# Small bucket first, alternating sort columns and a re-ordered last pass in a two-layer graph network

## Chip, core and metric

One core of a Trainium2 chip runs the whole program. Its engines are TensorE (PE; PEld is its weight load), VectorE (DVE), ScalarE (ACT), GpSimd (POOL) and SyncE (SP), each with its own instruction queue; they meet through semaphores. The metric is device time in microseconds of one execution, taken as the median of several runs.

## What is computed

Two graph layers over 3125 nodes of 256 values and 50000 edges, which come sorted by target. The first weighs each edge by a softmax over the edges of its target, the second has one weight matrix for each of eight edge types. Cut to what matters:

```python
h = jnp.maximum(_layernorm(x), 0.0)
for hd in range(4):                       # layer 0: 4 heads of 64
    z = h @ W[hd].T
    e = leaky_relu((z @ a_src)[src] + (z @ a_dst)[dst], 0.01)
    ex = jnp.exp(e - segment_max(e, dst)[dst])
    alpha = ex / segment_sum(ex, dst)[dst]
    outs.append(segment_sum(alpha[:, None] * z[src], dst))
x = x + concatenate(outs)
h = jnp.maximum(_layernorm(x), 0.0)
xt = einsum('ni,rio->rno', h, weight)     # layer 1: 8 relations
x = x + relu(segment_sum(xt[edge_type, dst], src) + bias)
```

## The kernel before

Nodes are cut into 25 buckets of 128 (`NB`), edges into 416 tiles of 128 (`NT`). For layer 0 the first 24 buckets have 17 tiles each (`T`) and the last one 8 (`TL`). Both layers gather one row per edge by GpSimd, one indirect transfer per tile: from the first table `z_table` (line 417) and, later, from the second table `xt_table` (line 430).

The time has four stretches. First the layer norm, the first table and the counts for sorting; then, from about 64 us, the loop of 25 passes, one per bucket, in which layer 0 is finished and the second table is made; then the second stream of gathers with layer 1; last the output.

In pass b the engines do this, each in the order in which its code is written out:

- GpSimd gathers the bucket's tiles into `G`, which holds two buckets. So it waits with the gathers of bucket b until bucket b - 2 has been summed (`s_agg`).
- VectorE makes `logits` (line 821 on) when the gathers have landed, the one-hot of the next bucket (`bucket_onehot`, line 677) and the turned one-hot of the one after (`bucket_turned`, line 694), multiplies the gathered rows by the weights in three parts (`messages`, line 833) and finishes the bucket (`finish_bucket`, lines 843 to 851) after TensorE's sum. `second_norm` of the bucket before (lines 855 and 856) stands behind the messages.
- ScalarE makes the exponentials (`weigh`, line 1022), the standard deviation (`deviation1`, line 1031), the normalized h (`next_h`, line 1037), and copies what TensorE leaves in its banks: the turned h (`copy_hT1`, line 1043) and the four parts of the second table (`copy_xt`, line 1050). Exponential and square root each need their own table, so a table load stands ahead of each.
- TensorE sums the bucket (`aggregate`, line 1264, two matmul records per tile), makes the scores of the next (line 1251), turns h of the bucket before (`turn_h1`, line 1274) and multiplies it by the eight weight matrices (`layer1_table`, line 1284). SyncE stores the result.

Beside it the loop sorts the edges by source for layer 1. In the first two passes that is ranks: TensorE sums (lines 1157 and 1158), VectorE takes each into `pos` (line 531), 25 in all; `RANK_CUTS` says how many ahead of pass 0, in pass 0 and in pass 1. `places` (lines 537 to 541) turns them into positions. From pass 2 on it is 400 sort columns, 17 or 18 per pass (`columns_of`): per column VectorE makes two one-hots (line 548), ScalarE one row of steps (line 952), TensorE two matmuls (line 1170), through ten slots. A column below 208 is 418 wide, one of the last 192 (`LATE`) 225 wide; the rest of the late columns follows during the second stream.

The second stream starts when the early part of the sort is done and all 25 pieces of the second table are stored:

```python
pool.wait_ge(s_sorted1[0], 1)
pool.wait_ge(s_xtout[0], 16 * (NB // 2 + 1))
pool.wait_ge(s_xtout[1], 16 * (NB // 2))
```

## Time and profile before

| | us |
|---|---|
| median of 3 runs (1192.28 to 1196.39) | 1194.49 |
| the profiled execution, its own time | 1196.96 |
| its span | 1195.1 |
| busy: TensorE, VectorE, ScalarE, GpSimd | 936.1, 849.9, 468.0, 805.9 |
| first stream of gathers, first issue to end of the last | 64.6 to 598.2 |
| second stream, first issue to end of the last | 646.7 to 1166.9 |

The span is what the engines' records cover; the execution's own time has a little around it. A timeline row is a start, the sum of what its instructions took, the engine, the line and operation, the tiles, how many instructions were merged, and in brackets the idle time ahead of them with what ended it. TensorE's clock is given as the granted share of full speed: 1.00 is 2.4 GHz, 0.50 is 1.2 GHz.

### The profile page before, as it was taken

What the parts mean: (1) busy time and instruction counts of PE and PEld (TensorE: products, weight loads), DVE (VectorE), ACT (ScalarE), POOL (GpSimd) and SP (SyncE); (2) the same over time, 40 slices, a digit from 0 to 9 for tenths busy, and PEclk for the clock granted to TensorE, in tenths of its full rate; (3) what the DMA queues carried; (4) which work ended last, traced back from release to release, by engine and by line L of the source; (5) the groups of instructions that cost most, each with busy time, mean ns of one, the idle gap of its engine ahead of it and who ended that gap; (6) DMA issues with size and microseconds to landing.
All of it is one profiled execution on the core that took longest, in us unless ns stands there. A gap on an engine that the chain in (4) does not pass through costs nothing.

```text
span 1195.1 us, 17369 instructions
## 1 busy us (share of the span) xinstructions
PE 936.1 (78%) x4569; PEld 681.1 (57%) x4569; DVE 849.9 (71%) x2414; ACT 468.0 (39%) x979; POOL 805.9 (67%) x852
## 2 busy tenths in 40 slices
PE   7975999999999999999995777766776556565652
PEld 6633677777777777777774444444444334344431
DVE  6656688888988899898873787877875444444434
ACT  3800366776767665665664333333320000000000
POOL 2166677777777777777702777777777777777770
PEclk9956899999999999999998888878877687776766
DMA  5464365665655656565522333333333333333356
GB/s 182 139 204 115 113 196 163 184 193 160 195 184 162 211 163 215 162 182 184 145 80 103 106 105 105 106 105 104 103 104 106 105 105 105 105 105 104 105 94 130
DMA packets 60907, 165.49 MB, mean 138 GB/s; under 512 B 15270, under 2 KB 27654, under 8 KB 57608
## 3 DMA queue, kind: packets, MB, share of 16 engines
q0 software_dynamic: 40528, 112.46, 34.7%
q1 hardware_dynamic: 19720, 51.95, 12.4%
q8 instruction: 33, 0.54, 0.2%
q10 hardware_dynamic: 592, 0.26, 0.1%
q14 instruction: 34, 0.28, 0.1%
HBM read 131.70 MB, written 33.30 MB: 138 GB/s over the span
## 4 chain that ended last, share of the span: by engine, by line
POOL 42%; PE 33%; issue 15%; DVE 4%; DMA 3%; ACT 2%; DVEq 0%; POOLq 0%; ACTq 0%
POOL G L430 31%; POOL G L417 11%; PE bank L1264 11%; PE bank L1284 8%; PE bank L1170 7%; DMA G<-xt_table,idx 2%; PE bank L1325 1%; PE bank L1101 1%; PE bank L1158 1%; ACT hn L979 1%; PE bank L1157 1%; PE bank L1129 1%; DVE scratch L677 1%; DVE G L833 1%; DMA z_table<-U 1%
## 5 line engine op out<-in xcount | busy, mean ns | idle before, releaser
L430 POOL DMA_INDIRECT G<-xt_table,idx x416 | 393.8, 947 | 174.9 <-issue 122.8
L417 POOL DMA_INDIRECT G<-z_table,idx x416 | 399.8, 961 | 136.7 <-issue 127.5
L1325 PE MATMUL bank<-G,scratch 128*128 128x256 f32 x832 | 322.1, 517 | 196.9 <-DMA G<-xt_table,idx 183.7
L1325 PEld LDWEIGHTS bank<-G,scratch 128*128 128x128 f32 x832 | 186.6, 252 | 262.6 <-issue 149.0
L913 DVE TENSOR_TENSOR U<-U,bank 128x256 f32 x416 | 174.0, 418 | 210.0 <-PE bank L1325 199.4
L1264 PE MATMUL bank<-G,scratch 128*128 128x260 f32 x832 | 200.3, 399 | 24.1 <-DVE G L833 24.1
L548 DVE TENSOR_SCALAR Ls<-iota,plo,dig 125x128 f16<-125x128 f16 x800 | 187.6, 333 | 30.0 <-PE bank L1170 30.0
L1264 PEld LDWEIGHTS bank<-G,scratch 128*128 128x128 f32 x832 | 161.2, 197 | 55.1 <-issue 29.6
L952 ACT ACTIVATE Hs<-step,nphi 125x418 f16<-125x418 f16 (+1 forms) x400 | 189.6, 554 | 0.0
L1284 PE MATMUL bank<-U,hT 128*128 128x256 f32 x800 | 177.1, 379 | 1.0 <-ACT hT L1043 1.0
L1284 PEld LDWEIGHTS bank<-U,hT 128*128 128x128 f32 x800 | 150.8, 190 | 21.8 <-issue 0.8
L1087 ACT ACTIVATE Hs<-step,nphi 125x193 f16<-125x193 f16 x192 | 87.3, 458 | 147.0 <-PE bank L1177 147.0
L1170 PE MATMUL bank<-Hs,Ls 125*128 125x418 f16 (+1 forms) x800 | 135.9, 300 | 1.7
L833 DVE TENSOR_TENSOR G<-G,bank 128x1536 f32<-128x1536 f32 (+3 forms) x75 | 117.8, 1625 | 8.5 <-ACT bank L1022 8.3
L677 DVE TENSOR_TENSOR scratch<-bank,lof 128x1024 f32<-128x1024 f32 (+1 forms) x78 | 122.3, 1569 | 1.3 <-DVE idx L574 0.6
L899 DVE TENSOR_SCALAR Ls<-iota,plo,dig 125x128 f16<-125x128 f16 x392 | 109.8, 332 | 8.6 <-ACT U L1082 8.5
L1170 PEld LDWEIGHTS bank<-Hs,Ls 125*128 125x128 f16 x800 | 68.9, 97 | 61.1 <-issue 27.4
L1050 ACT COPY U<-bank 128x512 f32<-128x512 f32 x100 | 55.6, 578 | 91.3 <-PE bank L1284 91.3
L1177 PE MATMUL bank<-Hs,Ls 125*128 125x193 f16 x384 | 76.9, 288 | 0.0
L1177 PEld LDWEIGHTS bank<-Hs,Ls 125*128 125x128 f16 x384 | 44.8, 117 | 42.4 <-issue 18.7
L1043 ACT COPY hT<-bank 128x256 f32<-128x256 f32 x25 | 9.3, 372 | 91.7 <-PE bank L1274 89.1
L531 DVE COPY_PREDICATED pos<-U,bank 125x400 f32<-125x400 uint16 x25 | 15.1, 603 | 25.5 <-PE bank L1158 25.4
(209 smaller groups left out, 518.1 us busy)
## 6 DMA issues: line engine op xcount, KB each, us to landing
xt_table<-U SPq DMA_DIRECT2D x25, 1024.0 KB, 5.9
rows<-lof_rows SPq DMA_DIRECT2D x22, 544.0 KB
G<-z_table,idx POOLq DMA_INDIRECT x416
G<-xt_table,idx POOLq DMA_INDIRECT x416, 2.7
z_table<-U SPq DMA_DIRECT2D x25, 132.0 KB, 1.8
xs<-in_x_dram SPq DMA_DIRECT2D x4, 768.0 KB, 11.3
out_dram<-xs SPq DMA_DIRECT2D x4, 640.0 KB
U<-in_L_gnn_weight_dram SPq DMA_DIRECT2D x2, 1024.0 KB, 8.1
```

Source lines behind the costliest of these rows:

```text
L417: pool.indirect_dma_start(G[:, b % 2 * T + k, :], None, z_table, bass.IndirectOffsetOnAxis(ap=idx0[:, q:q + 1], axis=0),).then_inc(s_g[b % ...
L430: pool.indirect_dma_start(G[:, t % (RB * K), 0:D], None, xt_table, bass.IndirectOffsetOnAxis(ap=idx1[:, t:t + 1], axis=0),).then_inc(s_g1[ ...
L548: V.tensor_scalar(Ls[:, slot, g, :], iota16[0:EP, 0:P], plo[w][:, ds(t, 1)], dig[w][:, g, ds(t, 1)], ALU.is_equal, ALU.mult).then_inc(s_L[ ...
L677: return V.tensor_tensor(into, numbers.rearrange("p (a n) -> p a n", a=1).to_broadcast((P, n, P)), lof[:, ds(t0, n)].rearrange("p (k a) -> ...
L833: V.tensor_tensor(z, z, weights[:, ks, :].rearrange("p k (h a) -> p k h a", a=1).to_broadcast((P, n, H, DH)), ALU.mult).then_inc(s_msg, 1)
L913: V.tensor_tensor(r, r, bank[k % AB][:, 0:D], ALU.add).then_inc(s_acc1, 1)
L952: A.activation(Hs[:, slot, 0:n], step16[0:EP, 0:n], ACT.Sign, bias=nphi[w][:, ds(t, 1)]).then_inc(s_H[w], 1)
L1170: last = T_.matmul(bank[banks + g][:, 0:n], Ls[:, slot, g, :], Hs[:, slot, 0:n], start=False, stop=False)
L1177: last = T_.matmul(bank[6 + g][:, NA + 1:NT + 2], Ls[:, slot, g, :], Hs[:, slot, 0:NT - NA + 1], start=False, stop=False)
L1264: last = T_.matmul(bank[0][:, 0:MW], O[:, at + k, :], G[:, at + k, 0:MW], start=(k == 0), stop=(k == n - 1))
L1284: last = T_.matmul(bank[XB[c % 2]][:, q * D:(q + 1) * D], hT[:, b % 2, j, :], w1s[:, j, 2 * c + q, :], start=(j == 0), stop=(j == 1))
L1325: T_.matmul(bank[k % AB][:, 0:D], O[:, s * K + k, :], G[:, s * K + k, 0:D], start=True, stop=True).then_inc(s_agg1, 1)
```

## The change

Three things, all of them in the order of work; what is computed stays. The buckets are taken in `ORDER`: the one of 8 tiles first, then the 24 of 17 tiles, and i counts passes from here on. `RANK_CUTS` goes from 13, 6 and 6 ranks to 3, 10 and 12. `COLUMN` alternates columns of the wide and of the narrow kind (208 and 192 of them) over the passes, where the wide ones all came first. And the last pass is written out differently: the columns, the turn and the second table's piece of bucket 23 stand ahead of the logits, exponentials, messages and sum of bucket 24.

```diff
 LAG = 4
 RANK_BANKS = (4, 2, 3)
-RANK_CUTS = (13, 19, NB)
+RANK_CUTS = (3, 13, NB)
...
-def columns_of(b):
-    return (0, 0) if b < 2 else ((b - 2) * EC // (NB - 2), (b - 1) * EC // (NB - 2))
+ORDER = [NB - 1] + list(range(NB - 1))
+
+
+def columns_of(i):
+    return (0, 0) if i < 2 else ((i - 2) * EC // (NB - 2), (i - 1) * EC // (NB - 2))
+
+
+def column_order():
+    whole, part = iter(range(EC - LATE)), iter(range(EC - LATE, EC))
+    return [next(part) if (n + 1) * LATE // EC > n * LATE // EC else next(whole) for n in range(EC)]
+
+
+COLUMN = column_order()
...
-            for b in range(NB):
-                if b >= 2:
-                    pool.wait_ge(s_agg, b - 1)
+            for i, b in enumerate(ORDER):
+                if i >= 2:
+                    pool.wait_ge(s_agg, i - 1)
                 for k in range(tiles_in(b)):
...
-            for b in range(NB):
-                c0, c1 = columns_of(b)
-                logits(b)
-                if b >= 2:
-                    columns(c0, c0 + 4)
-                if b + 1 < NB:
-                    bucket_onehot(b + 1)
-                if b + 2 < NB:
-                    bucket_turned(b + 2)
-                messages(b)
-                if b >= 1:
-                    second_norm(b - 1)
-                if b < 2:
-                    ranks(1, RANK_CUTS[b], RANK_CUTS[b + 1])
-                else:
-                    columns(c0 + 4, c1)
-                if b == 1:
+            for i in range(NB):
+                n0, n1 = columns_of(i)
+                if i == NB - 1:
+                    second_norm(i - 1)
+                    columns(n0, n1)
+                logits(i)
+                if 2 <= i < NB - 1:
+                    columns(n0, n0 + 4)
+                if i + 1 < NB:
+                    bucket_onehot(i + 1)
+                if i + 2 < NB:
+                    bucket_turned(i + 2)
+                messages(i)
+                if 1 <= i < NB - 1:
+                    second_norm(i - 1)
+                if i < 2:
+                    ranks(1, RANK_CUTS[i], RANK_CUTS[i + 1])
+                elif i < NB - 1:
+                    columns(n0 + 4, n1)
+                if i == 1:
                     places(1, own)
                     V.sem_inc(s_placed, 1)
-                finish_bucket(b)
+                finish_bucket(i)
...
-            for b in range(2, NB):
-                c0, c1 = columns_of(b)
-                copy_xt(b - 2, 0, 2)
-                weigh(b)
-                steps(c0, c0 + 4)
-                copy_xt(b - 2, 2, 4)
-                deviation1(b - 1)
-                steps(c0 + 4, c0 + 10)
-                next_h(b - 1)
-                copy_hT1(b - 1)
-                steps(c0 + 10, c1)
-            b = NB - 1
-            copy_xt(b - 1, 0, 2)
-            deviation1(b)
-            copy_xt(b - 1, 2, 4)
-            next_h(b)
-            copy_hT1(b)
-            copy_xt(b, 0, 4)
+            for i in range(2, NB - 1):
+                n0, n1 = columns_of(i)
+                copy_xt(i - 2, 0, 2)
+                weigh(i)
+                steps(n0, n0 + 4)
+                copy_xt(i - 2, 2, 4)
+                deviation1(i - 1)
+                steps(n0 + 4, n0 + 10)
+                next_h(i - 1)
+                copy_hT1(i - 1)
+                steps(n0 + 10, n1)
+            i = NB - 1
+            n0, n1 = columns_of(i)
+            copy_xt(i - 2, 0, 4)
+            deviation1(i - 1)
+            steps(n0, n0 + 6)
+            next_h(i - 1)
+            copy_hT1(i - 1)
+            steps(n0 + 6, n1)
+            copy_xt(i - 1, 0, 4)
+            weigh(i)
+            deviation1(i)
+            next_h(i)
+            copy_hT1(i)
+            copy_xt(i, 0, 4)
...
+                    pe.wait_ge(s_msg, 3 * i + m + 1)
                     for k in range(ks.start, ks.stop):
                         last = T_.matmul(bank[0][:, 0:MW], O[:, at + k, :], G[:, at + k, 0:MW], start=(k == 0), stop=(k == n - 1))
-                        if b < 2 and k in ranks_within:
-                            rank(1, RANK_CUTS[b] + ranks_within.index(k))
+                        if k in ranks_behind:
+                            rank(1, RANK_CUTS[i] + ranks_behind.index(k))
                 last.then_inc(s_agg, 1)
+                if i < 2:
+                    for b in range(RANK_CUTS[i] + len(ranks_behind), RANK_CUTS[i + 1]):
+                        rank(1, b)
...
-            ranks_within = [1, 3, 5, 10, 12, 14]
+            def columns(n0, n1):
+                for n in range(n0, n1):
+                    sort_column(1, 6, n, COLUMN[n], n % S)
+
+            ranks_behind = [[2, 5, 7], [2, 5, 8, 11, 13, 15, 16]] + [[]] * (NB - 2)
...
-            for b in range(NB):
-                c0, c1 = columns_of(b)
-                if b == 2:
+            for i in range(NB - 1):
+                n0, n1 = columns_of(i)
+                if i == 2:
                     pe.wait_ge(s_btc[1], 1)
                     open_sums(6)
-                if b >= 2:
-                    for t in range(c0, c0 + 4):
-                        sort_column(1, 6, t, t % S)
-                aggregate(b)
-                if b + 1 < NB:
-                    scores(b + 1)
-                if b == 1:
+                if i >= 2:
+                    columns(n0, n0 + 4)
+                aggregate(i, ranks_behind[i])
+                scores(i + 1)
+                if i == 1:
                     pe.wait_ge(s_rankc[1], NB)
-                if b >= 1:
-                    turn_h1(b - 1)
-                if b >= 2:
-                    for t in range(c0 + 4, c1):
-                        sort_column(1, 6, t, t % S)
-                if b == 1:
+                if i >= 1:
+                    turn_h1(i - 1)
+                if i >= 2:
+                    columns(n0 + 4, n1)
+                if i == 1:
                     pe.wait_ge(s_w1, 32)
-                if b >= 1:
-                    layer1_table(b - 1)
+                if i >= 1:
+                    layer1_table(i - 1)
+            n0, n1 = columns_of(NB - 1)
+            columns(n0, n0 + 6)
+            turn_h1(NB - 2)
+            columns(n0 + 6, n1)
+            layer1_table(NB - 2)
             close_sums(6, s_srt[1])
+            aggregate(NB - 1, [])
             turn_h1(NB - 1)
```

The remaining lines of the diff put i in place of b in semaphore counts and buffer halves, and `ORDER[i]` where a bucket's own data is meant.

VectorE, from the first ranks on to the end of pass 0 (`pos` takes ranks, `lg` and `ev` are logits, `scratch` the one-hot, `G` the messages), before:

```order
L531 COPY_PREDICATED pos<-U,bank 125x400 x13
L821 TENSOR_TENSOR lg<-G,bank 128x136
L823 TENSOR_TENSOR lg<-lg,bank 128x136 x2
L824 SCALAR_TENSOR_TENSOR ev<-lg 128x68
L825 TENSOR_SCALAR ev<-ev 128x68
L677 TENSOR_TENSOR scratch<-bank,lof 128x2176
L694 TENSOR_SCALAR OT<-rows,pidx 128x2176
L833 TENSOR_TENSOR G<-G,bank 128x6x256 x2
L833 TENSOR_TENSOR G<-G,bank 128x5x256
L531 COPY_PREDICATED pos<-U,bank 125x400 x6
L843 TENSOR_SCALAR rden<-bank 128x4
```

VectorE in the same place now:

```order
L544 COPY_PREDICATED pos<-U,bank 125x400 x3
L834 TENSOR_TENSOR lg<-G,bank 128x64
L836 TENSOR_TENSOR lg<-lg,bank 128x64 x2
L837 SCALAR_TENSOR_TENSOR ev<-lg 128x32
L838 TENSOR_SCALAR ev<-ev 128x32
L690 TENSOR_TENSOR scratch<-bank,lof 128x2176
L707 TENSOR_SCALAR OT<-rows,pidx 128x2176
L846 TENSOR_TENSOR G<-G,bank 128x3x256 x2
L846 TENSOR_TENSOR G<-G,bank 128x2x256
L544 COPY_PREDICATED pos<-U,bank 125x400 x10
L857 TENSOR_SCALAR rden<-bank 128x4
```

Ten ranks moved from ahead of the first logits to behind the first messages, which have 8 tiles where they had 17.

VectorE in pass 24 (`rstd` and `nmr` are the second norm of bucket 23, `Ls` the columns' one-hots), before:

```order
L821 TENSOR_TENSOR lg<-G,bank 128x64
L823 TENSOR_TENSOR lg<-lg,bank 128x64 x2
L824 SCALAR_TENSOR_TENSOR ev<-lg 128x32
L825 TENSOR_SCALAR ev<-ev 128x32
L548 TENSOR_SCALAR Ls<-iota,plo,dig 125x128 x8
L833 TENSOR_TENSOR G<-G,bank 128x3x256 x2
L833 TENSOR_TENSOR G<-G,bank 128x2x256
L855 RECIPROCAL rstd<-rstd 128x1
L856 SCALAR_TENSOR_TENSOR nmr<-mv,rstd 128x1
L548 TENSOR_SCALAR Ls<-iota,plo,dig 125x128 x28
```

VectorE in pass 24 now:

```order
L870 RECIPROCAL rstd<-rstd 128x1
L871 SCALAR_TENSOR_TENSOR nmr<-mv,rstd 128x1
L561 TENSOR_SCALAR Ls<-iota,plo,dig 125x128 x36
L834 TENSOR_TENSOR lg<-G,bank 128x136
L836 TENSOR_TENSOR lg<-lg,bank 128x136 x2
L837 SCALAR_TENSOR_TENSOR ev<-lg 128x68
L838 TENSOR_SCALAR ev<-ev 128x68
L846 TENSOR_TENSOR G<-G,bank 128x6x256 x2
L846 TENSOR_TENSOR G<-G,bank 128x5x256
```

The norm and 28 of the 36 one-hots moved from behind the messages to ahead of the logits, the other 8 from behind the logits.

ScalarE, from the exponentials of pass 24 to the copies behind its steps (`bank` and `G` are the exponentials, `Hs` a row of steps, `rstd` the deviation, `hn` and `hT` h and the turned h, `U` a part of the second table), before:

```order
L1022 ACT_TABLE_LOAD
L1022 ACTIVATE bank<-ev 128x32 [waits logits_ready]
L1023 ACTIVATE G<-ev 128x8x4
L952 ACTIVATE Hs<-step,nphi 125x225 [waits columns_sorted1] x4
L1050 COPY U<-bank 128x512 [waits xt_summed] x2
L1031 ACT_TABLE_LOAD
L1031 ACTIVATE rstd<-mv,epst 128x1 [waits var1_ready]
L952 ACTIVATE Hs<-step,nphi 125x225 [waits columns_sorted1] x6
L1037 ACTIVATE hn<-xs,nmr,rstd 128x256 [waits h1_turned,ln1_ready]
L1043 COPY hT<-bank 128x256 [waits xt_summed,h1_turned]
L952 ACTIVATE Hs<-step,nphi 125x225 [waits columns_sorted1] x8
L1050 COPY U<-bank 128x512 [waits xt_summed,xt_stored1]
```

ScalarE now, from the last steps of pass 24 on:

```order
L970 ACTIVATE Hs<-step,nphi 125x225 [waits columns_sorted1]
L1070 COPY U<-bank 128x512 [waits xt_summed,xt_stored1]
L1070 COPY U<-bank 128x512 [waits xt_summed] x3
L1040 ACT_TABLE_LOAD
L1040 ACTIVATE bank<-ev 128x68 [waits logits_ready]
L1041 ACTIVATE G<-ev 128x17x4
L1050 ACT_TABLE_LOAD
L1050 ACTIVATE rstd<-mv,epst 128x1 [waits var1_ready]
L1057 ACTIVATE hn<-xs,nmr,rstd 128x256 [waits h1_turned,ln1_ready]
L1063 COPY hT<-bank 128x256 [waits xt_summed,h1_turned]
L1070 COPY U<-bank 128x512 [waits xt_summed,xt_stored0]
L1070 COPY U<-bank 128x512 [waits xt_summed] x3
```

The last exponentials stood between the copies of bucket 22, ahead of all steps of pass 24; they now stand behind those steps and behind the four copies of bucket 23. TensorE's sum of the last bucket moved in the same way, behind the table of bucket 23.

## Rows read from the trace of the kernel before

**Rows 1.** GpSimd's timeline: start us, us, engine line operation, count [idle before].

```profile
73.88 0.95 POOL L417 DMA_INDIRECT G<-z_table,idx  x1 [0.31 <-issue]
...
136.58 0.94 POOL L417 DMA_INDIRECT G<-z_table,idx  x1 [4.51 <-PE bank L1264]
...
597.30 0.95 POOL L417 DMA_INDIRECT G<-z_table,idx  x1 [0.30 <-issue]
646.67 0.94 POOL L430 DMA_INDIRECT G<-xt_table,idx  x1 [48.43 <-DMA xt_table<-U]
```

**Rows 2.** The waits: who waited for whom, us in total, times, longest.

```profile
POOL G L417 <- PE bank L1264: 9.2, 6, 4.5
```

**Rows 3.** VectorE's timeline, from the ranks to pass 2's logits.

```profile
77.10 0.60 DVE L531 COPY_PREDICATED pos<-U,bank 125x400 f32<-125x400 uint16 x1 [0.44 <-PE bank L1158]
...
88.10 0.29 DVE L821 TENSOR_TENSOR lg<-G,bank 128x136 f32<-128x136 f32 x1
...
92.49 4.80 DVE L833 TENSOR_TENSOR G<-G,bank 128x1536 f32<-128x1536 f32 x3
...
110.51 0.16 DVE L843 TENSOR_SCALAR rden<-bank 128x4 f32<-128x4 f32 x1 [0.47 <-PE bank L1264]
...
112.50 0.28 DVE L821 TENSOR_TENSOR lg<-G,bank 128x136 f32<-128x136 f32 x1
...
135.91 0.37 DVE L537 CAST ti<-pos 125x400 int32<-125x400 f32 x1
...
139.91 0.28 DVE L821 TENSOR_TENSOR lg<-G,bank 128x136 f32<-128x136 f32 x1
```

**Rows 4.** TensorE's timeline in passes 0 and 1.

```profile
94.38 2.07 PE L1264 MATMUL bank<-G,scratch 128*128 128x260 f32 x4 [6.32 <-DVE G L833]
...
97.23 2.10 PE L1264 MATMUL bank<-G,scratch 128*128 128x260 f32 x4
...
118.76 2.07 PE L1264 MATMUL bank<-G,scratch 128*128 128x260 f32 x4 [7.87 <-DVE G L833]
```

**Rows 5.** Windows: stretch, length, busy us (count) per engine, PEclk, DMA, GB/s.

```profile
94.00:104.00 10.00, 9.62 (x21) 5.62 (x22) 5.10 (x6) 0.00 (x0) 7.56 (x8) 0.51 0.53 166
...
110.00:118.00 8.00, 0.89 (x20) 0.64 (x18) 7.14 (x17) 1.99 (x4) 5.73 (x6) 0.75 0.28 73
```

**Rows 6.** VectorE's timeline in passes 22 to 24.

```profile
568.95 0.29 DVE L821 TENSOR_TENSOR lg<-G,bank 128x136 f32<-128x136 f32 x1 [1.47 <-DMA G<-z_table,idx]
...
590.17 0.29 DVE L821 TENSOR_TENSOR lg<-G,bank 128x136 f32<-128x136 f32 x1 [0.98 <-DMA G<-z_table,idx]
...
614.01 2.42 DVE L833 TENSOR_TENSOR G<-G,bank 128x768 f32<-128x768 f32 x3 [2.67 <-ACT bank L1022]
...
618.48 6.33 DVE L548 TENSOR_SCALAR Ls<-iota,plo,dig 125x128 f16<-125x128 f16 x28
```

**Rows 7.** TensorE's timeline in passes 19, 22 and behind the last.

```profile
512.43 9.38 PE L1264 MATMUL bank<-G,scratch 128*128 128x260 f32 x34 [1.79 <-DVE G L833]
...
576.73 7.69 PE L1264 MATMUL bank<-G,scratch 128*128 128x260 f32 x34 [1.59 <-DVE G L833]
...
584.94 4.06 PE L1170 MATMUL bank<-Hs,Ls 125*128 125x225 f16 x28
...
634.29 7.17 PE L1284 MATMUL bank<-U,hT 128*128 128x256 f32 x32 [0.46 <-ACT hT L1043]
```

**Rows 8.** ScalarE's timeline in pass 24 and behind it.

```profile
612.48 1.28 ACT L1022 ACT_TABLE_LOAD   x1
...
617.88 0.29 ACT L1031 ACTIVATE rstd<-mv,epst 128x1 f32<-128x1 f32 x1
...
632.74 0.60 ACT L1037 ACTIVATE hn<-xs,nmr,rstd 128x256 f32<-128x256 f32 x1
...
641.50 0.58 ACT L1050 COPY U<-bank 128x512 f32<-128x512 f32 x1 [1.14 <-PE bank L1284]
```

**Rows 9.** The page's groups: line engine op xcount | busy, mean ns | idle.

```profile
L952 ACT ACTIVATE Hs<-step,nphi 125x418 f16<-125x418 f16 (+1 forms) x400 | 189.6, 554 | 0.0
```

181 lines of the change are left out of this document (93 added, 88 removed).

## The prediction

> **What bounds the kernel now.** I read first which engine never rests. GpSimd issues 416 row gathers from the first table and 416 from the second, and its own timeline [rows 1] shows one stream with a single hole: the gather at 136.58 is the 52nd, the one at 597.30 is the 416th, so 364 gathers take 460.7 us, 1.266 us each. Then nothing is issued for 48.43 us, until the second table has been stored and the second stream begins at 646.67. The wait list [rows 2] puts only 9.2 us of waiting inside the first stream on TensorE, six times; six ordinary gaps of 0.3 us, as in front of most gathers, are in that, so at most 7.4 us can be gained there. From 646.67 on the second stream issues at the same pace to the end, 1195.1, and nothing in the change touches it. So the reader should look at one number only: when the first gather of the second stream is issued (T). The time changes by what T changes.
>
> T is set by two things: how late the first stream runs, which the early passes decide, and how long the chain is from the logits of the last full bucket to the store of the last piece of the second table. I cost them one after the other. Passes are numbered 0 to 24; l is the start of pass 23's logits.
>
> **The middle of the loop.** Alternating long and short columns evens out TensorE's passes (columns 418 and 225 wide). But the first stream waits at most 7.4 us in all, and those waits lie mostly at its start, so what TensorE gains in the long passes comes back as waiting for gathers. I cost it at nothing; the GpSimd stream covers it.
>
> **The start.** Before, 13 ranks run ahead of pass 0: the logits of pass 0 start at 88.10. With three ranks the third is taken at 77.10 + 0.60 = 77.7 [rows 3], and the eight gathers of the small bucket have been issued by 74.8 (the eighth at 73.88, [rows 1]). So pass 0 starts at 77.7, 10.4 us earlier. What becomes of it:
> - Logits to messages take 92.49 - 88.10 = 4.4 with 17 tiles; I take 4.1 for 8. Messages to aggregate are 94.38 - 92.49 = 1.9 [rows 3, 4] for a first third of six tiles; 1.1 for three. The aggregate starts at 82.9.
> - Two tiles and a rank take 97.23 - 94.38 = 2.85 there [rows 4], at granted clock 0.51, the lower of the two levels [rows 5]; a rank is about 1.0 of it, a tile 0.93. Eight tiles and the two ranks among them: 9.4, to 92.3.
> - Eight ranks are still to come, between 0.60 each (VectorE's part) and 1.04 (with the idle time in front of it, [rows 3]): 4.8 to 8.3. The clock rises about then, so 6.2 and VectorE's last 0.6: 99.1. Finishing the bucket takes 112.50 - 110.51 = 2.0 [rows 3]. Logits 1 start at 101.1, 11.4 earlier than before.
> - Logits to aggregate 118.76 - 112.50 = 6.3; aggregate to the gather it lets go 136.58 - 118.76 = 17.8, with six ranks among its tiles as before. The gathers of pass 3 start at 125.2 instead of 136.58.
> - Now six ranks lie behind the last tile, where none lay: 6 x 0.62 and 0.4, to 129.0. Places and finish 139.91 - 135.91 = 4.0 [rows 3]. Logits 2 start at 133.0, only 6.9 earlier. Aggregate 2 starts 7.8 later (576.73 - 568.95, [rows 6, 7]) and takes 7.7: it ends at 148.5, and pass 4's gathers go at 148.7.
> - By then 8 + 3 x 17 = 59 gathers are out. Before, the 60th was issued at 136.58 + 8 x 1.266 = 146.7. The stream is **2.0 us later**, not ten earlier: the small bucket gives nine gathers less cover for the same chain, and twelve ranks follow instead of six. Ends: ranks all at 0.60 and a clock that rises some 3 us sooner give 1.0 earlier; ranks at 1.04 and a low clock through aggregate 1 (17 tiles at 0.93, six ranks at 1.0) give 10.9 later. I take 2.0, since it keeps the rows' own mixture of clocks.
>
> **The end.** Now 17 gathers follow those of pass 23, where 8 followed. The loop waits for gathers at its end (logits 568.95 and 590.17, [rows 6], both behind a gather), so l moves from 590.17 by -9 x 1.266 = -11.4 and +2.0, to 580.8. From l, before, T comes 646.67 - 590.17 = 56.5 later. After:
> - To the end of aggregate 23, the scores and the turn: 7.8 + (584.94 - 576.73 = 8.2) = 16.0 [rows 6, 7]. Thirteen columns are 26 x 0.145 = 3.8 if all short; half are long, 4.2: 20.2. The table of bucket 22 and its four copies: 634.29 to 641.50 + 0.58 = 7.8 [rows 7, 8]: 28.0.
> - Here the change adds a wait. VectorE now begins the last pass with the second norm of bucket 23, which needs ScalarE's square root, and that stands behind all four copies. Queued behind it on VectorE are the 18 columns and the last logits; TensorE waits for the columns. VectorE has been done since about l + 20. Square root to columns: 618.48 - 617.88 = 0.6 [rows 6, 8]: 28.6.
> - ScalarE makes 18 steps of 0.474 (189.6 / 400, [rows 9]) = 8.5, and between them h, the turn and the copy, 634.29 - 632.74 = 1.55 [rows 7, 8]; VectorE's 36 one-hots at 0.226 [rows 6] are shorter. The last column is in at 38.7. The table of bucket 23 and its copies, 7.8: 46.5.
> - Only then comes the last exponential: table load and exponential to messages, 614.01 - 612.48 = 1.5: 48.0. First third 1.9, aggregate of 17 tiles 7.7 (was 8 tiles), finish 2.0, root and norm 0.6, h to table 1.55, table to T 646.67 - 634.29 = 12.4: **74.1**.
> The chain is 17.6 longer. The last gathers land some 21 us after l, before the last columns even begin, so their cover is gone: what was put ahead of the logits outlasts the wait that it was to fill by about 15 us.
>
> **The clock.** In this chain TensorE stands idle twice for over 3 us, ahead of aggregate 24 and ahead of the last table. In the trace it idles 7.87 us ahead of the work at 118.76, and the granted clock over 110 to 118 is 0.75: high at first, low on arrival [rows 4, 5]. After 1.79 idle one aggregate took 9.38 instead of 7.69 [rows 7]. I add that 1.7 once; the ends are 0 and a low level throughout (aggregate 34 x 0.465 = 15.8, 8.1 more; the table's 7.2 doubled): 0 to 15. The Trainium skill, "TensorE: Matmul & The Clock Gate", section "HAM oscillation — how this bites in real kernels", says that idle gaps let the clock fall, so that each following burst starts at half rate. By it both gaps would be charged, 3.4 instead of 1.7: 1206.1, still inside the forecast's own range below.
>
> **The sum.** 17.6 - 11.4 + 2.0 + 1.7 = +9.9. The profiled span of 1195.1 becomes 1205.0, that execution's 1196.96 becomes 1206.9, and the median of the runs, 1194.49, which lies 2.5 below it, becomes **1204.4**, 0.8% more.
>
> **Rivals.**
> - *The start is kept.* If aggregate 1 ended at about 118 instead of 125, gathers would never wait and the stream would gain the whole 7.4. For it: logits 0 do start 10 us earlier. Against it: twelve ranks among and behind the passes. T then moves 17.6 - 11.4 - 7.4 = -1.2, with the clock's 1.7 about +0.5: 1193 to 1195, no slower. Only with a tail some 4 us shorter than my sum would it be faster by a measurable amount.
> - *The clock stays low through the tail*, which the two gaps speak for and the pass with 9.38 us, which recovered, against. It costs 6 to 15 instead of 1.7: 1209 to 1217.
> - *Late first gathers.* The second layer's weights load while the eight gathers land; each microsecond by which logits 0 are late is one of the total, up to 10. Nothing shows it: 1206 to 1213.
>
> **How the numbers follow.** Forecast 0.66, with its own range 1199 to 1209; start kept 0.12; low clock 0.13; late gathers 0.09. A change under 0.3%, 3.6 us, cannot be told from none. Faster needs the first rival and a shorter tail: 0.04. The same: the rest of that rival and the foot of the forecast, 0.11. Slower 0.85. The range 1198 to 1212 leaves out most of the first rival and the far half of the second.
>
> **What would show it.** The first gather of the second stream should be issued near 656; the wait in front of it should be longer than 48.4, near 56; pass 3's gathers should wait some 6 us for aggregate 1 and pass 4's 2; VectorE should idle some 8 us ahead of the square root in the last pass, ScalarE's last exponential should follow four copies, and the last aggregate should start some 50 us after pass 23's logits. I am wrong if the first stream ends before 592, or if the last logits start less than 25 us after pass 23's.

## The result and the profile after

The changed kernel takes 1205.68 us (median of 4 runs, 1203.95 to 1206.43) against 1193.40 before (4 runs, 1192.28 to 1196.39): 1.0091 of it, 95% interval 1.0065 to 1.0116. The profiled execution is its shortest, 1203.95 with a span of 1202.1, and that of before, 1196.96, is longer than any of its four; between these two the step is only 7.0. The first gather of the second stream (T) comes at 654.53 where it came at 646.67, 7.9 later, and what lies behind it is as long as before, 547.6 and 548.4.

GpSimd's timeline of the changed kernel (start, us, engine line operation, count, idle time ahead): the two gathers of the first stream that wait for TensorE, the last one of that stream, and the first of the second. They answer to [rows 1].

```profile
121.14 0.94 POOL L430 DMA_INDIRECT G<-z_table,idx  x1 [3.72 <-PE bank L1291]
...
145.76 0.94 POOL L430 DMA_INDIRECT G<-z_table,idx  x1 [3.49 <-PE bank L1291]
...
596.46 0.95 POOL L430 DMA_INDIRECT G<-z_table,idx  x1 [0.30 <-issue]
654.53 0.94 POOL L443 DMA_INDIRECT G<-xt_table,idx  x1 [57.13 <-DMA xt_table<-U]
```

The first stream now waits twice, and its last gather is issued 0.84 earlier than before (596.46 against 597.30). What is lost lies in one wait, 57.13 instead of 48.43. The wait list, beside [rows 2], says the same in two lines:

```profile
POOL G L443 <- DMA xt_table<-U: 57.1, 1, 57.1
...
POOL G L430 <- PE bank L1291: 7.2, 2, 3.7
```

VectorE's timeline, with the logits of passes 0, 1, 2 and 23 (lines 834), then the second norm of bucket 23 (870), the 36 one-hots of the last columns (561), the last logits and the last messages (846); beside [rows 3] and [rows 6]:

```profile
79.74 0.22 DVE L834 TENSOR_TENSOR lg<-G,bank 128x64 f32<-128x64 f32 x1 [2.55 <-DMA G<-z_table,idx]
...
100.83 0.27 DVE L834 TENSOR_TENSOR lg<-G,bank 128x136 f32<-128x136 f32 x1
...
129.65 0.28 DVE L834 TENSOR_TENSOR lg<-G,bank 128x136 f32<-128x136 f32 x1
...
577.98 0.29 DVE L834 TENSOR_TENSOR lg<-G,bank 128x136 f32<-128x136 f32 x1 [0.82 <-DMA G<-z_table,idx]
...
605.77 0.16 DVE L870 RECIPROCAL rstd<-rstd 128x1 f32<-128x1 f32 x1 [8.14 <-ACT rstd L1050]
...
606.04 8.10 DVE L561 TENSOR_SCALAR Ls<-iota,plo,dig 125x128 f16<-125x128 f16 x36
614.06 0.29 DVE L834 TENSOR_TENSOR lg<-G,bank 128x136 f32<-128x136 f32 x1
...
624.92 4.82 DVE L846 TENSOR_TENSOR G<-G,bank 128x1536 f32<-128x1536 f32 x3 [9.41 <-ACT bank L1040]
```

Pass 23's logits start at 577.98, 12.2 earlier than the 590.17 of [rows 6]. From there VectorE stands for 8.14 in front of the second norm, then does the columns, and only 36.1 after pass 23's logits come the last ones, whose gathers had landed long before. Then it stands again, 9.41, for the last exponentials. ScalarE's timeline, beside [rows 8], has the reason for both: the square root behind the fourth copy of bucket 22, and the load of the exponential's table behind the fourth copy of bucket 23 (622.76):

```profile
605.44 0.30 ACT L1050 ACTIVATE rstd<-mv,epst 128x1 f32<-128x1 f32 x1
...
622.76 0.58 ACT L1070 COPY U<-bank 128x512 f32<-128x512 f32 x1 [1.14 <-PE bank L1314]
623.36 1.28 ACT L1040 ACT_TABLE_LOAD   x1
```

TensorE's timeline: the first two sums of buckets with ranks among them (beside [rows 4]), and the tail with the table of bucket 23, the last sum, the last turn and the last table (beside [rows 7]).

```profile
85.03 2.94 PE L1291 MATMUL bank<-G,scratch 128*128 128x260 f32 x6 [8.15 <-DVE G L846]
...
88.75 2.60 PE L1291 MATMUL bank<-G,scratch 128*128 128x260 f32 x6
...
107.15 2.94 PE L1291 MATMUL bank<-G,scratch 128*128 128x260 f32 x6 [8.86 <-DVE G L846]
...
110.87 1.79 PE L1291 MATMUL bank<-G,scratch 128*128 128x260 f32 x6
...
113.07 1.58 PE L1291 MATMUL bank<-G,scratch 128*128 128x260 f32 x6
...
615.64 7.08 PE L1314 MATMUL bank<-U,hT 128*128 128x256 f32 x32
...
626.82 9.33 PE L1291 MATMUL bank<-G,scratch 128*128 128x260 f32 x34 [3.74 <-DVE G L846]
639.66 0.44 PE L1304 MATMUL bank<-ident,hn 128*128 128x128 f32 x2 [3.51 <-ACT hn L1057]
640.57 8.75 PE L1314 MATMUL bank<-U,hT 128*128 128x256 f32 x32 [0.46 <-ACT hT L1063]
```

In the tail TensorE idles 3.74 and 3.51, and the bursts behind these gaps take 9.33 and 8.75, where the same 34 and 32 matmuls took 7.69 and 7.17 in [rows 7]. The windows of these bursts, beside [rows 5], have a granted clock (PEclk, ahead of the last two columns) of 0.83, a mean over both levels. The stretch of the first gathers is shown with them, where DMA is 0.95 busy.

```profile
74.00:85.00 11.00, 2.88 (x13) 1.06 (x14) 6.92 (x12) 0.35 (x2) 8.40 (x9) 0.50 0.95 318
...
626.00:636.00 10.00, 9.18 (x34) 7.54 (x34) 3.74 (x3) 0.36 (x1) 0.00 (x0) 0.83 0.06 26
640.00:650.00 10.00, 8.86 (x33) 7.13 (x32) 5.33 (x12) 2.77 (x6) 0.00 (x0) 0.83 0.01 2
```

So the loop reaches pass 23 sooner by 12.2, and the way from there to T is 76.55 instead of 56.50: 20.05 lost, 12.2 won, 7.9 in all.

### The profile page after: what moved, and what is told of

It is laid out like the page before. It is cut to its first block, busy times and chain, and to the rows that moved or that the text cites. A ratio compares the mean times of both kernels' runs of the same rounds, so it can differ in the third digit from the quotient of the medians.

```text
span 1202.1 us, 17369 instructions
## 1 busy us (share of the span) xinstructions
PE 923.8 (77%) x4569; PEld 677.0 (56%) x4569; DVE 850.8 (71%) x2414; ACT 467.8 (39%) x979; POOL 806.0 (67%) x852
## 4 chain that ended last, share of the span: by engine, by line
POOL 57%; issue 21%; PE 11%; DVE 4%; DMA 4%; ACT 2%; DVEq 0%; POOLq 0%; ACTq 0%
POOL G L443 31%; POOL G L430 26%; PE bank L1291 4%; PE bank L1314 3%; DMA G<-xt_table,idx 2%; PE bank L1362 1%; ACT Hs L970 1%; PE bank L1128 1%; DMA G<-z_table,idx 1%; DVE pos L544 1%; DVE G L846 0%; PE bank L1197 0%; DVE scratch L690 0%; DMA e_dst<-in_dst_dram 0%; DVE Ls L561 0%
## 5 line engine op out<-in xcount | busy, mean ns | idle before, releaser
L1362 PEld LDWEIGHTS bank<-G,scratch 128*128 128x128 f32 x832 | 185.2, 250 | 264.0 <-issue 159.8
L1291 PE MATMUL bank<-G,scratch 128*128 128x260 f32 x832 | 195.9, 393 | 29.2 <-DVE G L846 29.1
L561 DVE TENSOR_SCALAR Ls<-iota,plo,dig 125x128 f16<-125x128 f16 x800 | 188.1, 335 | 21.2 <-PE bank L1197 20.4
L1291 PEld LDWEIGHTS bank<-G,scratch 128*128 128x128 f32 x832 | 159.1, 195 | 60.9 <-issue 36.7
L1314 PE MATMUL bank<-U,hT 128*128 128x256 f32 x800 | 181.2, 386 | 1.0 <-ACT hT L1063 1.0
L1314 PEld LDWEIGHTS bank<-U,hT 128*128 128x128 f32 x800 | 153.6, 194 | 23.2 <-issue 0.9
L1197 PE MATMUL bank<-Hs,Ls 125*128 125x418 f16 (+1 forms) x800 | 131.1, 301 | 11.1 <-ACT Hs L970 7.7
```

The lines of the kernel that those rows point to most:

```text
L561: V.tensor_scalar(Ls[:, slot, g, :], iota16[0:EP, 0:P], plo[w][:, ds(t, 1)], dig[w][:, g, ds(t, 1)], ALU.is_equal, ALU.mult).then_inc(s_L[ ...
L1197: last = T_.matmul(bank[banks + g][:, 0:n], Ls[:, slot, g, :], Hs[:, slot, 0:n], start=False, stop=False)
L1291: last = T_.matmul(bank[0][:, 0:MW], O[:, at + k, :], G[:, at + k, 0:MW], start=(k == 0), stop=(k == n - 1))
L1314: last = T_.matmul(bank[XB[c % 2]][:, q * D:(q + 1) * D], hT[:, i % 2, j, :], w1s[:, j, 2 * c + q, :], start=(j == 0), stop=(j == 1))
L1362: T_.matmul(bank[k % AB][:, 0:D], O[:, s * K + k, :], G[:, s * K + k, 0:D], start=True, stop=True).then_inc(s_agg1, 1)
```

## Experiments

Each experiment is the changed kernel with the edit shown, unless it says otherwise. In the table l is the start of pass 23's logits and T the first gather of the second stream, both in the profiled execution; the ratio is to the kernel before on the same chip (1193.40 for the change, 1193.8 to 1194.5 for the others). The first gather of all is issued at 63.86 to 66.33 in these executions; l and T carry this spread, T - l does not.

| run | small bucket | columns | last pass | median us | ratio, 95% interval | l | T | T - l |
|---|---|---|---|---|---|---|---|---|
| before | last | wide first | usual | 1193.40 | 1 | 590.17 | 646.67 | 56.50 |
| the change | first | alternate | new | 1205.68 | 1.0091 (1.0065 to 1.0116) | 577.98 | 654.53 | 76.55 |
| usual_last_pass | first | alternate | usual | 1190.52 | 0.9971 (0.9957 to 0.9985) | 579.10 | 640.97 | 61.87 |
| small_last | last | alternate | new | 1208.65 | 1.0112 (1.0086 to 1.0138) | 591.30 | 664.68 | 73.38 |
| columns_only | last | alternate | usual | 1196.70 | 1.0019 (1.0001 to 1.0037) | 586.84 | 646.39 | 59.55 |
| wide_first | first | wide first | usual | 1191.02 | 0.9972 (0.9960 to 0.9984) | 579.15 | 639.32 | 60.17 |
| old_cuts | first | alternate | new | 1205.94 | 1.0096 (1.0070 to 1.0122) | 578.09 | 656.20 | 78.11 |
| weights_first | first | alternate | new, edited | 1201.39 | 1.0063 (1.0047 to 1.0078) | 578.32 | 651.55 | 73.23 |
| filler | first | alternate | new, filled | 1202.86 | 1.0075 (1.0062 to 1.0088) | 577.19 | 650.66 | 73.47 |
| cols_early | first | none in 23, 24 | usual | 1186.00 | 0.9932 (0.9919 to 0.9945) | 581.50 | 636.04 | 54.54 |
| no_late_columns | first | none in 23, 24 | new, no waits | 1190.54 | 0.9967 (0.9954 to 0.9980) | 582.62 | 641.72 | 59.10 |
| small_last_cols_early | last | none in 23, 24 | usual | 1187.51 | 0.9949 (0.9932 to 0.9966) | 587.07 | 636.72 | 49.65 |
| tuned | first | none in 23, 24 | usual, edited | 1184.50 | 0.9919 (0.9905 to 0.9934) | 582.72 | 636.13 | 53.41 |

**The last pass undone** (usual_last_pass). The rest of the change stays; ScalarE's order, not shown, goes back in the same way.

```diff
-                if i == NB - 1:
-                    second_norm(i - 1)
-                    columns(n0, n1)
                 logits(i)
-                if 2 <= i < NB - 1:
+                if i >= 2:
                     columns(n0, n0 + 4)
...
-            columns(n0, n0 + 6)
-            turn_h1(NB - 2)
-            columns(n0 + 6, n1)
-            layer1_table(NB - 2)
             close_sums(6, s_srt[1])
-            aggregate(NB - 1, [])
...
```

> The changed kernel with the last pass in the order of the kernel before: small bucket first, new rank cuts and alternating columns stay. My theory (the loss is the order of the last pass; the last gathers cover 21 us of it): pass 23's logits stay at 578, the last logits come 17 x 1.266 = 21.5 later, at 599.5, their sum 7.6 later and it takes 7.4 (17 tiles), ends at 614.5; from there the 26.9 that the kernel before took from the end of its last sum to T: T = 641.4, 5.2 earlier than before, 13.1 earlier than the change; time near 1190.7. Rival (the small bucket first is itself what costs, since 17 gathers follow pass 23's): T stays within 3 us of the changed kernel's 654.5, time 1201 to 1205.

T came at 640.97 and the time at 1190.52, both within 0.5 of my theory's numbers. TensorE's timeline has the last sum, the columns behind it, the table of bucket 23 and the last table; the row below them is VectorE's, the last logits:

```profile
607.13 7.69 PE L1281 MATMUL bank<-G,scratch 128*128 128x260 f32 x34
614.65 0.38 PE L1294 MATMUL bank<-ident,hn 128*128 128x128 f32 x2
614.87 2.91 PE L1187 MATMUL bank<-Hs,Ls 125*128 125x418 f16 x20
...
619.41 7.08 PE L1304 MATMUL bank<-U,hT 128*128 128x256 f32 x32
...
628.57 7.17 PE L1304 MATMUL bank<-U,hT 128*128 128x256 f32 x32 [0.46 <-ACT hT L1060]
...
600.33 0.29 DVE L834 TENSOR_TENSOR lg<-G,bank 128x136 f32<-128x136 f32 x1 [1.58 <-DMA G<-z_table,idx]
```

The line to look at is the first: it has no bracket, so TensorE came from its own work straight to the last sum. The wait for the last gathers, which the new order fills, was not there on TensorE. VectorE waited for them (1.58 at 600.33), TensorE did not. The new order brings the table of bucket 23 forward by 2.7, from l + 40.3 to l + 37.7, and puts behind it a sum that cost no waiting where it stood. The last pass as written costs 13.6 in T and 15.2 in the medians; without it the change would have been 0.3% faster than before. Where the 14.7 of T - l go can be read off TensorE, which has the same 289 matmul records from l to the end of the last table in both: it idles 11.75 of 71.34 in the changed kernel and 1.80 of 56.64 here, 9.95 more, and is busy 59.59 instead of 54.84, 4.75 more, at a granted clock of 0.95 instead of 1.00.

**The last pass alone** (small_last): bucket order and rank cuts as before; TensorE's places for the ranks (`ranks_behind`, not shown) go with them.

```diff
-RANK_CUTS = (3, 13, NB)
+RANK_CUTS = (13, 19, NB)
...
-ORDER = [NB - 1] + list(range(NB - 1))
+ORDER = list(range(NB))
...
```

> The changed kernel with the small bucket last again and the rank cuts of the kernel before: alternating columns and the re-ordered last pass stay. My theory: pass 23's logits near 590 as before; the chain of the changed kernel from there to T, 76.6, less 9 tiles of the last sum (9 x 0.46 = 4.1) and 2.4 of its messages, 70: T = 660, 13 later than before, time near 1209. Rival (the re-ordered pass costs only because it stands with a full bucket behind it): T within 4 us of the 646.7 of before, time 1193 to 1198.

1208.65, as my theory has it; the rival falls. With a small bucket behind it the last pass costs 12.0 (against columns_only, 1196.70). The profiled execution is its longest, 1214.78, so its T of 664.68 belongs to an execution 6.1 longer than the median.

**Alternation** (columns_only, the kernel before with the new `COLUMN` alone; and wide_first from the other side).

> The kernel before with nothing but the alternating columns. My theory (the first stream is paced by GpSimd, TensorE's long passes are covered): T within 2 us of 646.7, time 1191 to 1196, no difference that can be told. Rival (TensorE, busy 39.9 of 40 us in the passes with wide columns, holds back pass 23's logits): T 4 to 8 earlier, time 1185 to 1190. Second rival (the wide columns that now fall into the last two passes lengthen the tail, 18 x 2 x 0.072 us): T 2.6 later, time 1196 to 1197.

> The run with the usual last pass, with the columns in the order of the kernel before again (wide ones first): small bucket first and new rank cuts alone. My theory (alternation buys nothing, because the first stream has GpSimd as its limit in the wide passes too, and it brings wide columns into passes 23 and 24, where TensorE is the path: 3.05 more from pass 23's logits to T in the run with the columns alone): T 2.5 to 3 earlier than the 641.0 of the usual last pass, time 1187 to 1188.5. Rival (with wide columns throughout passes 2 to 13 TensorE falls behind and the stream waits): first stream ends over 2 us later than 597.5, time 1190 or more.

The edit of wide_first, on top of usual_last_pass:

```diff
-COLUMN = column_order()
+COLUMN = list(range(EC))
```

With the columns alone T stayed (646.39) and the median rose by 2.9, 0.2%, to 1196.70: no gain, and the second rival's time rather than my theory's. Its tail is 3.05 longer than before's, as that rival says; T stayed only because pass 3's gathers were issued at 133.89 instead of 136.58, before any column is made. From there to the last gather its stream takes 460.16, before's 460.72, so alternating won it 0.6. Wide_first did not come out at 1187 to 1188.5, my theory's numbers, but at 1191.02, level with usual_last_pass. Its tail is shorter, by 1.7, but its stream lost what it had: its pass 4 gathers were issued at 144.60, 2.0 earlier than in usual_last_pass (146.64), since its first gather came at 63.90 instead of 66.23, and the wait for the second table begins at 598.50 against 598.39. The gathers' waits for TensorE (us in total, times, longest) and a window in the wide passes show where, first usual_last_pass, then wide_first (the window has busy time and count for PE, PEld, DVE, ACT, POOL; then PEclk, DMA, GB/s):

```profile
POOL G L430 <- PE bank L1281: 6.3, 2, 3.4
...
200.00:240.00 40.00, 39.54 (x234) 31.52 (x233) 35.41 (x107) 27.13 (x55) 30.56 (x32) 1.00 0.61 189
```

```profile
POOL G L430 <- PE bank L1281: 11.6, 11, 3.4
...
200.00:240.00 40.00, 39.92 (x225) 29.68 (x224) 35.11 (x107) 27.64 (x51) 29.13 (x31) 1.00 0.59 185
```

With wide columns TensorE is busy 39.92 of 40, GpSimd is busy 29.13 instead of 30.56, and its gathers wait for TensorE 11 times instead of twice: TensorE holds them back there. So the rival holds for the stream and my theory for the tail, and in the medians they cancel.

**The rank cuts** (old_cuts): 13, 6 and 6 ranks as before, small bucket still first; the list of ranks among pass 1's tiles, not shown, loses one.

```diff
-RANK_CUTS = (3, 13, NB)
+RANK_CUTS = (13, 19, NB)
...
```

> The changed kernel with the rank cuts of the kernel before, 13 ranks ahead of pass 0, 6 in each of passes 0 and 1. My theory (the ten ranks moved behind the first logits buy an earlier start, which the small bucket's lost cover eats up): logits 0 at 88.1, pass 3's gathers at 126.7 instead of 121.1, the stream 3 to 5.5 later, time 1207 to 1209.5. Rival (the ranks cost the same wherever they stand, since TensorE and VectorE must do all 25 before pass 2): pass 4's gathers within 1 us of 145.8, time 1203 to 1205.

My theory falls, and the rival's gather comes out, with a time 0.9 over its range. Logits 0 came at 86.96, 7.2 later than in the changed kernel, and pass 4's gathers at the same time. GpSimd's timeline, at the gathers that wait for TensorE:

```profile
99.55 0.94 POOL L430 DMA_INDIRECT G<-z_table,idx  x1 [4.53 <-PE bank L1291]
...
124.08 0.95 POOL L430 DMA_INDIRECT G<-z_table,idx  x1 [3.18 <-PE bank L1291]
...
145.82 0.94 POOL L430 DMA_INDIRECT G<-z_table,idx  x1 [0.57 <-PE bank L1291]
```

The stream waits three times, 8.3 in all, instead of twice, 7.2, and is at 145.82 where it was at 145.76. All 25 ranks must be done ahead of pass 2, wherever they stand; the time is the same within the spread (1205.94 and 1205.68). Its T - l is 1.56 longer with the same tail: among its last columns the granted clock fell to 0.50 (609.1 to 611.0), where the changed kernel's profiled execution has 1.00.

**The wait that was added** (weights_first): last logits ahead of norm and columns, exponentials directly behind the square root.

```diff
                 if i == NB - 1:
+                    logits(i)
                     second_norm(i - 1)
                     columns(n0, n1)
-                logits(i)
+                else:
+                    logits(i)
...
             deviation1(i - 1)
+            weigh(i)
             steps(n0, n0 + 6)
...
             copy_xt(i - 1, 0, 4)
-            weigh(i)
```

> The changed kernel with the last logits ahead of the second norm and the columns on VectorE, and the last exponentials directly behind the square root on ScalarE instead of behind the four copies of bucket 23; TensorE's order as in the change. My theory (of the tail's loss, the part from the end of the table of bucket 23 to the last aggregate is the added wait): the last aggregate starts when that table ends, 4 earlier, and at the higher clock level, 1.6 less; T near 649, time near 1200. The rest of the loss against the usual last pass, 8 us, stays, since TensorE makes the columns and the table ahead of the last sum. Rival (the wait on VectorE and ScalarE is the whole loss): T 641 to 644, time 1190 to 1194. Second rival (moving the exponentials only pushes the steps and the table back by the same): T 654, time 1205.

T - l fell by 3.3, not 5.6, and the time to 1201.39. TensorE's timeline, at the first columns and the last sum:

```profile
608.42 0.73 PE L1199 MATMUL bank<-Hs,Ls 125*128 125x418 f16 x4 [3.21 <-DVE Ls L561]
...
625.49 7.61 PE L1293 MATMUL bank<-G,scratch 128*128 128x260 f32 x34
```

The last sum follows the table without a gap and runs at full rate, as expected. But the exponentials stand ahead of ScalarE's steps now, which begin 1.93 behind the root instead of 0.20 (607.65 and 605.64); the first columns come after 3.21 of waiting instead of 1.71, and the table of bucket 23 starts at l + 39.9 instead of l + 37.7. So the second rival holds for 2.2 of it. T - l is still 11.4 longer than in usual_last_pass: TensorE idles 7.0 more between l and the end of the last table and is busy 4.4 more. What each piece of the new order has in that was not separated.

**The clock** (filler): matmuls on zeros in the two gaps.

```diff
+            for n in range(14):
+                T_.matmul(bank[6 + n % 2][:, 0:NT + 2], zeros16[0:EP, 0:P], zeros16[0:EP, 0:NT + 2], start=False, stop=False)
             close_sums(6, s_srt[1])
             aggregate(NB - 1, [])
+            for n in range(14):
+                T_.matmul(bank[1][:, 0:NT + 2], zeros16[0:EP, 0:P], zeros16[0:EP, 0:NT + 2], start=True, stop=True)
```

> The changed kernel with 14 matmuls on zeros added in front of the closing of the sort sums and 14 more behind the last aggregate, about 3.0 us each time (12 of 418 columns took 2.60), where TensorE stood idle for 3.74 and 3.51 us. My theory (the idle gaps let TensorE's clock fall, and each burst behind one is charged 1.6: 9.33 instead of 7.69 for the aggregate, 8.75 instead of 7.17 for the table): both bursts run at the higher level, T 3.2 earlier, near 651.3, time near 1202.5. Rival (the fillers only delay what they stand ahead of, and the bursts are slow for another reason, say the banks): bursts stay at 9.3 and 8.8, time 1205 to 1209.

```profile
621.89 2.64 PE L1350 MATMUL bank<-zeros 125*128 125x418 f16 x14
...
626.15 7.69 PE L1291 MATMUL bank<-G,scratch 128*128 128x260 f32 x34 [1.27 <-DVE G L846]
633.68 2.64 PE L1354 MATMUL bank<-zeros 125*128 125x418 f16 x14
637.36 0.44 PE L1304 MATMUL bank<-ident,hn 128*128 128x128 f32 x2 [1.04 <-ACT hn L1057]
638.26 7.17 PE L1314 MATMUL bank<-U,hT 128*128 128x256 f32 x32 [0.46 <-ACT hT L1063]
...
626.00:636.00 10.00, 9.85 (x48) 7.75 (x48) 4.88 (x11) 0.01 (x1) 0.00 (x0) 1.00 0.01 2
```

TensorE's timeline and window: with the gaps filled the sum takes 7.69 and the last table 7.17, at a clock of 1.00. T - l is 3.08 shorter and the median 2.8 lower, as my theory has it; the intervals of the two ratios overlap, so it is the rows that show it.

**Columns out of the tail** (cols_early): with the usual last pass, all 400 columns in passes 2 to 22.

```diff
-    return (0, 0) if i < 2 else ((i - 2) * EC // (NB - 2), (i - 1) * EC // (NB - 2))
+    last = NB - 2
+    return (0, 0) if i < 2 else (min(i - 2, last - 2) * EC // (last - 2), min(i - 1, last - 2) * EC // (last - 2))
...
```

> The changed kernel with the last pass in the order of the kernel before, and all 400 columns in passes 2 to 22, 19 or 20 in each, none in passes 23 and 24. My theory (in the tail TensorE is never idle for more than 1 us, so its column work there, 4.4 and 1.3 us in each of two passes, is on the path, while the passes before have GpSimd as their limit and some cover): the first stream ends within 2 us of 597.5; the last sum cannot start before 606.5 because of its gathers, so only the 4.4 behind it and what lies ahead of it are gained: T 4 to 6 earlier than with the usual last pass, 635 to 637, time 1185 to 1187. Rival (the passes have no room, TensorE is busy 38.3 to 39.7 of 40 us, and 11.6 us more of columns push the logits of pass 23 back): T 641 to 648, time 1190 to 1198.

1186.00: as my theory has it, 0.7% below the kernel before and 0.4% below usual_last_pass. The passes had most of the room: l is 2.4 later than in usual_last_pass, T - l 7.3 shorter.

**The new order without its waits** (no_late_columns): on top of this, a last pass in the changed kernel's order, with the root among the copies of bucket 22 and the exponentials ahead of those of bucket 23. ScalarE's part of the edit:

```diff
-            copy_xt(i - 2, 0, 4)
+            copy_xt(i - 2, 0, 2)
             deviation1(i - 1)
-            steps(n0, n0 + 6)
+            copy_xt(i - 2, 2, 3)
             next_h(i - 1)
+            copy_xt(i - 2, 3, 4)
             copy_hT1(i - 1)
-            steps(n0 + 6, n1)
-            copy_xt(i - 1, 0, 4)
             weigh(i)
+            copy_xt(i - 1, 0, 4)
```

> As the run before with the columns in passes 2 to 22, and a last pass in the changed kernel's order but with its waits taken out: no columns in it, the square root and h of bucket 23 among the copies of bucket 22, the last exponentials ahead of the copies of bucket 23. The table of bucket 23 then fills the time in which TensorE waits for the last gathers. My theory: table of bucket 23 at 603 to 610, last sum to 618, last table from 622.5, T near 635, time 1184 to 1186, some 2 below the run before; the idea of the change works once what stands ahead of the last logits is shorter than the gathers' 21 us. Rival (the path then goes through ScalarE, which has copies, exponentials and two roots in 20 us): T 637 to 641, time 1187 to 1191.

Neither my number nor the claim behind it, but the rival's time: T 641.72, 1190.54, 4.5 above cols_early. TensorE's timeline, first of cols_early (the tables of buckets 22 and 23 around the last sum, then the last table), then of no_late_columns (table of bucket 23, last sum, last turn, last table):

```profile
598.21 7.17 PE L1305 MATMUL bank<-U,hT 128*128 128x256 f32 x32 [0.46 <-ACT hT L1061]
606.03 7.69 PE L1282 MATMUL bank<-G,scratch 128*128 128x260 f32 x34 [0.64 <-DVE G L847]
...
614.40 7.17 PE L1305 MATMUL bank<-U,hT 128*128 128x256 f32 x32 [0.46 <-ACT hT L1061]
...
623.65 7.17 PE L1305 MATMUL bank<-U,hT 128*128 128x256 f32 x32 [0.46 <-ACT hT L1061]
```

```profile
607.45 7.17 PE L1314 MATMUL bank<-U,hT 128*128 128x256 f32 x32 [0.73 <-ACT hT L1063]
...
614.82 7.62 PE L1291 MATMUL bank<-G,scratch 128*128 128x260 f32 x34
625.95 0.69 PE L1304 MATMUL bank<-ident,hn 128*128 128x128 f32 x2 [3.52 <-ACT hn L1057]
627.10 9.40 PE L1314 MATMUL bank<-U,hT 128*128 128x256 f32 x32 [0.46 <-ACT hT L1063]
```

In cols_early the last sum starts 0.64 behind the table of bucket 22: even without columns TensorE has no time to fill while the last gathers come. And the table of bucket 23, which covered finish, root and h of the last bucket as long as it stood behind the last sum, no longer does: TensorE idles 3.52 there, where it idled 0.82 in cols_early, and the last table takes 9.40, 2.2 more, at a granted clock of 0.77. From l to the end of the last table TensorE idles 2.3 longer than in cols_early and is busy 2.2 longer, which together is the 4.6 by which T - l is longer.

**What the small bucket's place is worth without late columns, and a last edit** (small_last_cols_early: the kernel before with alternating columns in passes 2 to 22; tuned: cols_early with two edits).

> The kernel before with the alternating columns in passes 2 to 22, none in 23 and 24: bucket order, rank cuts and the last pass as before. It asks what the small bucket's place is worth once the columns are out of the tail. My theory (with the small bucket last the last sum is short, 3.7 instead of 7.7, but pass 23's logits are 9 gathers later, 11.4 less what TensorE lags behind): last table starts at 624.5 to 626, T 637 to 638.5, time 1187 to 1189, within 3 of the same thing with the small bucket first (1186.0). Rival (the place of the small bucket is what pays): T 641 to 645, time 1191 to 1195.

> The run with the columns in passes 2 to 22 and the usual last pass, with two more edits of the tail: h of the last bucket ahead of the last copy of the table before, and the sort sums closed at the start of pass 23. My theory (both stand between the last two tables on TensorE, 0.52 of zeros and 0.82 of waiting for h): T 1.3 earlier, 634.7, time 1184.7. Rival (the copies of that table hold the banks anyway): T 636, time 1186.

```diff
-            copy_xt(i - 1, 2, 4)
+            copy_xt(i - 1, 2, 3)
             next_h(i)
+            copy_xt(i - 1, 3, 4)
             copy_hT1(i)
...
+                if i == NB - 2:
+                    close_sums(6, s_srt[1])
```

1187.51 with the small bucket last, as my theory has it, against 1186.00 with it first: the intervals of their ratios overlap. With columns in the tail the same step, bucket order and rank cuts together, was worth 6.2 (columns_only to usual_last_pass). Tuned took 1184.50 and its T - l is 1.1 shorter, as expected: its last two tables start 8.12 apart (615.61 and 623.73) instead of 9.25. Its profiled T of 636.13 is the rival's, because its pass 4's gathers were 1.2 later (147.31 against 146.09). It has the lowest median: 0.9919 of the kernel before (0.9905 to 0.9934) and 21 below the change; its interval overlaps that of cols_early.

## Why the prediction was right

The forecast was 1204.4 and slower by 0.8%; it came to 1205.68 and 1.0091. The mechanism is the one forecast, an added wait in front of a chain whose cover is gone: usual_last_pass shows that the order of the last pass is the loss, and the steps below show the chain running as forecast. T was forecast at 656.6 and measured at 654.53: the start was sized 2.85 too late and the tail 0.75 too short. That the median came so close is in part luck. The sum gave a step of 9.9; the profiled pair has 7.9 in T and 7.0 in time, and the medians 12.3, since the profiled execution lies 3.6 above the median for before and 1.7 below it for after.

- *The middle at nothing.* It held for the time, and in the order of before for the stream too (columns_only, 0.6). With the small bucket first it did not hold for the stream: TensorE holds the gathers back in the wide passes, and alternating wins 2.0 there; the tail gives 1.7 back.
- *The start, 2.0 later.* It was 0.84 earlier, so this term was 2.85 too high; l came at 577.98 where 580.8 was forecast. Logits 0 started 2.0 later than forecast, since the gathers landed late (2.55 of waiting at 79.74, the third rival's mechanism). Logits 1 were right again (101.1 forecast, 100.83 measured): from the start of pass 0's sum to the finish of its bucket 13.8 passed where 16.2 was forecast. What was mis-sized is the clock among the ranks: in the sum of pass 1 six matmuls took 1.79 and then 1.58 instead of 2.94, and the sum went from 107.15 to 121.14 in 14.0 where I had taken the 17.8 of before; the granted clock is 0.85 there against 0.65. Pass 3's gathers came 4.1 earlier than forecast and waited 3.7, not 6; pass 4's came 2.9 earlier and waited 3.5, not 2. And 17.8 was one execution's number: from the start of that sum to pass 3's gathers the four runs in the bucket order and with the rank cuts of before (before, columns_only, small_last, small_last_cols_early) take 15.0 to 17.8, the eight with the new start (all but old_cuts) 13.6 to 14.1. Why the new order gets the higher clock sooner was not separated. That the ten moved ranks buy nothing was right in the sum; old_cuts shows it, though I then expected a loss of 3 to 5.5 from putting them back, which did not come.
- *The tail, +17.6, with 1.7 for the clock.* T - l was 76.55 where 75.8 was forecast. Step by step, from l, forecast and measured: square root 28.0 and 27.5, columns 28.6 and 28.1, table of bucket 23 38.7 and 37.7, messages 48.0 and 46.9, last sum 49.9 and 48.8. From the last sum to T 24.2 was forecast, without the clock, and 27.7 measured. So up to the sum I was 1.1 too high, behind it 3.5 too low: the clock took 1.6 twice (9.33 and 8.75 against 7.69 and 7.17), and I had charged it once. In the profiled execution, that is: old_cuts, with the same tail, took 1.56 longer.
- *The cover.* The prediction said that what was put ahead of the last logits outlasts the gathers by about 15. The last logits came 36.1 after l, and in usual_last_pass, behind their gathers alone, 21.2: 14.9. What the prediction missed is that TensorE had nothing to wait for even there; the one version of the new order that was tried without its columns and waits (no_late_columns) did not pay either.
- *Rivals.* The start was kept for 0.8 of its 7.4. The clock did not stay low through the tail: it cost 3.2, below the 6 to 15 of that rival. Late gathers happened, and lateness at logits 0 is passed on for the most part: in four executions with the same loop up to pass 23 (filler, the changed kernel, weights_first, usual_last_pass), whose first gathers are issued at 63.87 to 66.23, logits 0 start at 78.97, 79.74, 80.14 and 81.65, and l follows at 577.19, 577.98, 578.32 and 579.10. The 2.0 that they cost at the start is hidden in the total by the faster sums behind them. (In old_cuts the ranks, not the gathers, set logits 0.)

## What to carry to other kernels

Before work is moved ahead of a wait, look at whether the engine that sets the end waits there at all: here VectorE waited for the gathers and TensorE, which makes the tail, did not. A piece of work that stands behind the last sum may be the cover for the small steps that follow that sum, and moving it forward uncovers them. What shortened this tail was taking work out of it into passes that have room (0.4% here, usual_last_pass to cols_early), not turning its order round.

## What the runs showed of the hardware

Idle gaps of 3.74 and 3.51 on TensorE cost 1.6 each in the burst behind them, at a granted clock of 0.83 over the stretch, and matmuls on zeros in the gaps gave it all back, though 1.27 and 1.04 of each gap stayed idle. In no_late_columns a gap of 3.52 cost the last table 2.2 (9.40 against 7.17). The Trainium skill, "TensorE: Matmul & The Clock Gate", section "HAM oscillation — how this bites in real kernels", says that idle gaps throttle the bursts that follow; the trace agrees, at both gaps. A gap of 1.71 ahead of the last columns went differently in different executions: in the changed kernel the granted clock stayed at 1.00, in old_cuts, with the same instructions there, it fell to 0.50 over 609.1 to 611.0.

At the start late landing was the surprise: with DMA 0.95 busy and 318 GB/s over 74 to 85, the eight gathers of the small bucket, the last issued at 73.78, kept logits 0 waiting until 79.74, 6.0 later; for the second stream the profile gives a median of 2.8 from issue to landing. Beside the 15 gathers of 66 to 85, the DMA list has two loads of the second layer's weights (1024 KB each) and two of rows (544 KB each) there, and the trace of before has the weights in the same stretch. No run takes them out, so that they delay the gathers is not shown.
